# Ordering the second direction's relations by edge count and gathering half of its first block early

**Profile.** The page is one execution under the profiler, slowest core; times in us unless marked ns, Lnnn a source line. Parts: engine busy times, 40 slices in busy tenths (PEclk is TensorE's granted clock), DMA queues, the critical chain, the costliest instruction groups (busy, mean ns, idle before and its releaser), DMA issues.

```text
span 2511.4 us, 43912 instructions
## 1 busy us (share of the span) xinstructions
PE 2044.7 (81%) x9498; PEld 942.3 (38%) x9499; DVE 1804.2 (72%) x4148; ACT 1008.5 (40%) x2131; POOL 1316.7 (52%) x1336
## 2 busy tenths in 40 slices
PE   3699989999999999989999987888776666665277
PEld 2344444444444444444444433333232222221143
DVE  6567887986777777777788867879798555455911
ACT  5545656545444544444344424424244100000422
POOL 1000000005666666666777657777777777776344
PEclk9999999999999999999999999999999788788589
DMA  9333222336877777777888867776777777776654
GB/s 338 117 114 116 101 93 105 109 116 218 243 229 243 232 227 233 230 223 215 272 259 258 251 196 203 202 206 189 207 202 200 238 234 222 232 221 196 220 180 136
DMA packets 213801, 503.87 MB, mean 201 GB/s; under 512 B 29381, under 2 KB 62149, under 8 KB 213570
## 3 DMA queue, kind: packets, MB, share of 16 engines
q0 software_dynamic: 106432, 348.09, 47.6%
q10 hardware_dynamic: 86256, 113.01, 12.8%
q1 hardware_dynamic: 20882, 40.08, 4.5%
HBM read 401.57 MB, written 101.71 MB: 200 GB/s over the span
## 4 chain that ended last, share of the span: by engine, by line
PE 49%; POOL 20%; DVE 12%; issue 10%; DMA 4%; ACT 3%; DVEq 1%; ACTq 1%; SPq 0%; POOLq 0%
POOL gath L406 19%; PE bank L685 15%; PE bank L652 9%; PE bank L654 9%; PE bank L653 9%; PE bank L666 4%; DVE trow L1081 2%; DMA gath<-ffn_rows,wstage 2%; DVE acc L1075 1%; PE bank L635 1%; DVE ohc L1042 1%; DVE gath L911 1%; DVE ohr L1039 1%; DVE mov L1047 1%; DMA gath<-table,gidx 1%
## 5 line engine op out<-in xcount | busy, mean ns | idle before, releaser
L406 POOL DMA_INDIRECT gath<-table,gidx x1252 | 1228.2, 981 | 1016.1 <-DMA table<-trow 534.0
L685 PE MATMUL bank<-gath,oh 128*128 x3112 | 825.9, 403 | 262.8 <-SPq L344 155.2
L1075 DVE SCALAR_TENSOR_TENSOR acc<-bank,ex,acc 128x512 f32 x778 | 583.8, 750 | 252.7 <-PE bank L685 197.7
L685 PEld LDWEIGHTS bank<-gath,oh 128*128 128x128 f16 x3112 | 313.4, 101 | 712.8 <-issue 504.8
L652 PE MATMUL bank<-big 128*128 128x512 f16 x1360 | 518.5, 381 | 24.8 <-ACT bank L508 22.8
L653 PE MATMUL bank<-big 128*128 128x512 f16 x1360 | 517.5, 381 | 0.0
L654 PE MATMUL bank<-big 128*128 128x512 f16 x1360 | 517.5, 380 | 0.0
L508 ACT ACTIVATE bank<-bias,ex 128x512 f32<-128x512 f32 x340 | 234.6, 690 | 319.5 <-DVE trow L1081 215.4
L515 ACT ACTIVATE trow<-bank 128x512 f16<-128x512 f32 x320 | 189.9, 593 | 301.4 <-PE bank L654 298.0
L1081 DVE SCALAR_TENSOR_TENSOR trow<-bank,trow 128x512 f16<-128x512 f32 x320 | 220.1, 688 | 114.9 <-ACT trow L515 111.4
L529 ACT ACTIVATE mov<-ohc,big 128x156 f16<-128x156 f16 (+1 forms) x626 | 213.9, 413 | 197.3 <-DVE ohc L1042 197.3
(11 more groups left out here) (207 smaller groups left out, 1253.6 us busy)
## 6 DMA issues: line engine op xcount, KB each, us to landing
table<-trow ACTq DMA_DIRECT2D x320, 256.0 KB, 2.6
gath<-table,gidx POOLq DMA_INDIRECT x1252, 3.9
big<-in_L_gnn_W_rel SPq DMA_DIRECT2D x16, 1024.0 KB, 6.8
wstage<-in_L_gnn_W_rel ACTq DMA_DIRECT2D x60, 256.0 KB, 3.0
big<-in_L_ffn_W ACTq DMA_DIRECT2D x8, 1024.0 KB, 5.7
ffn_rows<-acc SPq DMA_DIRECT2D x20, 256.0 KB, 2.0
ffn_rows<-trow SPq DMA_DIRECT2D x20, 256.0 KB, 2.0
gath<-in_x SPq DMA_DIRECT2D x19, 256.0 KB, 2.9
```

What stands on the lines that cost most here:

```text
L406: pool.indirect_dma_start(out=gath[:, v * 2 * D:(v + 1) * 2 * D], out_offset=None, in_=table[d].ap(), in_offset=bass.IndirectOffsetOnAxis( ...
L685: mm = nc.tensor.matmul(ps, oh[:, e % HOTS, v * P:(v + 1) * P], gath[:, bass.ds(rows_at + (2 * v + h) * D, D)], start=(v == 0 and h == 0), ...
L1075: V.scalar_tensor_tensor(out=tile, in0=ag[e % 3][:, :], scalar=agg_scale, in1=tile, op0=ALU.mult, op1=ALU.add).then_inc(agg_read, 1)
```

**Timings so far.**

- measured, median of 3: 2514.36 us (2507.0 to 2516.58)
- profiled execution: 2513.19 us, its span 2511.4 us
- TensorE matmul busy: 2044.7 us (81%)
- VectorE busy: 1804.2 us (72%)
- GpSimd busy: 1316.7 us (52%)
- ScalarE busy: 1008.5 us (40%)
- gathers from the tables: 1252, 981 ns each on GpSimd
- shares of the chain that ended last: PE 49%, POOL 20%, DVE 12%, issue 10%, DMA 4%, ACT 3%

**Computes.**

```python
N, E, D, R = 2500, 80000, 512, 8
h_self = y @ W_self.T + b_self                       # y = layernorm(x)
H_all = einsum('rod,nd->rno', W_rel, y) + b_rel      # 2R = 16 relations
msg_to_heads = H_all[rel, tails]
msg_to_tails = H_all[rel + R, heads]
x = x + relu(h_self + segment_sum(msg_to_heads, heads) + segment_sum(msg_to_tails, tails))
# FFN: each row of layernorm(x) is multiplied by one of 8 matrices W[k], k from its first element
x = x + sum_k (mem == k) * (layernorm(x) @ W[k])
```

**Patch.** A count of the edge types over the first block's columns ranks the 8 relations (`order`); the edges' type is replaced by its rank on GpSimd, and the second direction's weights and biases are loaded in that order by a register, so the largest four types come first. The second direction's first block is sorted by 40 bins instead of 20 (ranks 0 to 3, then 4 to 7, 20 node tiles each), which adds 20 entries to it. The first 39 of its 78 pairs wait for four of the eight tables only, and its first 39 entries are summed in the last 16 slots of the projections; the first direction's entries are packed into the slots before those. The projections of the first direction rotate over 4 PSUM banks instead of 2. The FFN fetches into 8 buffers instead of 4, and its loops are unrolled with the register loads ahead of the waits.

```diff
+EARLY = R // 2
+SPLIT = NB
+EARLY_PAIRS = PAIRS[0] // 2
...
-ENTRY_FROM = TILES + 3
-LAST_SLOT = 2 * TILES + ED
-GROUP_SLOTS = [(46, 80), (160, 32), (196, 32), (232, 32), (272, 40), (326, 56), (396, 60), (470, 60)]
-TABLE_SLOTS = [154, 188, 222, 258, 306, 374, 448, 524]
-LIST_SLOTS = [157, 193, 229, 265, 314, 384, 458, 532]
+ENTRY_FROM, ENTRY_TO = TILES + 3, 2 * TILES - 16
+GROUP_SLOTS = [(46, 80), (158, 32), (193, 32), (228, 32), (263, 33), (326, 56), (396, 60), (470, 60)]
+TABLE_SLOTS = [154, 187, 222, 257, 293, 374, 448, 524]
+LIST_SLOTS = [157, 191, 226, 261, 297, 384, 458, 532]
...
-RANK_SLOTS = (23, 44, 111)
+RANK_SLOTS = (23, 44)
+TYPE_SLOT = 30
+RANK2_SLOT, RANK2_SLOTS = 111, 48
...
+def bins(blk):
+
+    return 2 * NT if blk == SPLIT else NT
...
+LATE = ED + EARLY_PAIRS
+LAST_SLOT = 2 * TILES + ALL - LATE
...
+    first, last, e0, e1 = (ENTRY_FROM, ENTRY_TO, 0, ED) if t < ENTRY_TO else (ENTRY_TO, 2 * TILES, ED, LATE)
+    at = max(t - first, 0)
+    return range(e0 + (e1 - e0) * at // (last - first), e0 + (e1 - e0) * max(t + 1 - first, 0) // (last - first))
...
+        pj4 = bank[0:2] + bank[5:7]
...
+        def tile_bank(t):
+
+            return pj4[t % 4] if t < TILES else pj[t % 2]
...
+            after(nc.gpsimd.tensor_scalar(spare[0], e_type[:, 0:EC], 0.0, type_at[:, 0:1], ALU.is_equal, ALU.mult))
+            for r in range(1, R):
+                after(nc.gpsimd.tensor_scalar(spare[1], e_type[:, 0:EC], float(r), type_at[:, r:r + 1], ALU.is_equal,
+                                              ALU.mult))
+                after(nc.gpsimd.tensor_tensor(spare[0], spare[0], spare[1], ALU.add))
+            nc.gpsimd.tensor_copy(e_type[:, 0:EC], spare[0]).then_inc(mapped, 1)
...
                 if k == 0:
-                    for u in range(4):
-                        pool.wait_ge(row_out[u], 16 * (1 + R * ITS * (d + 1)))
+                    tables_stored(R if d == 0 else R + EARLY)
                 for i in range(PAIRS[k]):
-                    gather_pair(pair_base(blk) + i, d)
+                    if blk == 0 and i == 5:
+                        pool.wait_ge(gath_free, 2)
+                    if blk == SPLIT and i == EARLY_PAIRS:
+                        tables_stored(2 * R)
+                    early = blk == SPLIT and i < EARLY_PAIRS
+                    gather_pair(pair_base(blk) + i, table[d].ap()[0:EARLY * NPAD, :] if early else table[d].ap())
...
-            for t in range(4):
+            for t in range(FRING):
                 fetch(t)
             for t in range(FT):
                 send(t)
-                if t + 4 < FT:
-                    fetch(t + 4)
+                if t + FRING < FT:
+                    fetch(t + FRING)
...
+                if R <= w < SELF:
+                    if q == 0:
+                        if w == R:
+                            act.wait_ge(ordered, 1)
+                            act.nop(nofuse=True)
+                        relation[w] = act.value_load(order[0:1, w - R:w - R + 1], min_val=0, max_val=R - 1)
...
-                place = 4 * (pair_base(blk) + i + NT - 1) - tile * 4
+                tile, place = at, 4 * (pair_base(blk) + i + NT - 1) - at * 4
+                if blk == SPLIT:
+                    tile = at % NT
+                    upper = nc.s_assert_within(at - tile, min_val=0, max_val=NT)
+                    place = upper * UPPER_STEP + place
...
+                    if third == 2:
+                        rank_first(0, COLS[0][1], NT + b)
+                        rank_scan(0, NT + b, base + 7)
+                        rank_keep(0, COLS[0][1], base + 8)
```

More of the change, by code:

```diff
@@ L40 @@
 PAIRS = [n // 2 for _, n in COLS]
-ENTRIES = [q + NT - 1 for q in PAIRS]
-PD, ED = sum(PAIRS), sum(ENTRIES)
+PD = sum(PAIRS)
+EARLY = R // 2
+SPLIT = NB
+EARLY_PAIRS = PAIRS[0] // 2
 RING = 9
@@ L67, in pair_base, with bin_base, entries @@
     return PD * (blk // NB) + sum(PAIRS[:blk % NB])
+def bins(blk):
+    return 2 * NT if blk == SPLIT else NT
+def bin_base(blk):
+    return NT * (blk % NB) + (NT if blk > SPLIT else 0)
+def entries(blk):
+    return PAIRS[blk % NB] + bins(blk) - 1
 def entry_base(blk):
-    return ED * (blk // NB) + sum(ENTRIES[:blk % NB])
+    return sum(entries(b) for b in range(blk))
 def entry_block(e):
@@ L82, in group_base @@
     return sum(GROUPS) * (blk // NB) + sum(GROUPS[:blk % NB])
+ED, ALL = entry_base(NB), entry_base(2 * NB)
+ALL_BINS = [sum(bins(NB * d + k) for k in range(NB)) for d in range(2)]
+LATE = ED + EARLY_PAIRS
+LAST_SLOT = 2 * TILES + ALL - LATE
 def slot_entries(t):
     if t >= 2 * TILES:
[L88 to L91, removed]
+        return range(LATE + t - 2 * TILES, min(LATE + t - 2 * TILES + 1, ALL))
+    first, last, e0, e1 = (ENTRY_FROM, ENTRY_TO, 0, ED) if t < ENTRY_TO else (ENTRY_TO, 2 * TILES, ED, LATE)
+    at = max(t - first, 0)
+    return range(e0 + (e1 - e0) * at // (last - first), e0 + (e1 - e0) * max(t + 1 - first, 0) // (last - first))
 def slot_groups(t):
@@ L176, in build @@
         mov = sb("mov", [P, 2, CG, 2 * WIN], F16)
-        loc = sb("loc", [P, 4 * (PD + NT), 2], F16)
+        loc = sb("loc", [P, UPPER + COLS[0][1] + 4 * NT, 2], F16)
+        order = sb("order", [P, R], I32)
         gidx = sb("gidx", [P, 4 * PD], I32)
@@ L197, in build @@
         ones_h = met_h[:, P + 2 * WIN:2 * P + 2 * WIN]
-        part = sb("part", [32, 1], F32)
+        part = sb("part", [64, 1], F32)
         node1 = sb("node1", [P, NT], I32)
@@ L276, in build @@
         counted = sem("counted")
+        prepared = sem("prepared")
+        type_step = sem("type_step")
+        types_in = sem("types_in")
+        types_out = sem("types_out")
+        ordered = sem("ordered")
+        mapped = sem("mapped")
         placed = sem("placed")
@@ L302, in build @@
         f_idx = sem("f_idx")
-        f_got = [sem(f"f_got{i}") for i in range(4)]
+        f_got = [sem(f"f_got{i}") for i in range(FRING)]
         f_tr = sem("f_tr")
@@ L395, in _, with after, gather_pair @@
             nc.gpsimd.iota(node1[:, :], pattern=[[P, NT]], base=1, channel_multiplier=1).then_inc(consts_i, 1)
-            pool.wait_ge(y_ready, NT)
+            done = [0]
+            def after(ins):
+                done[0] += 1
+                ins.then_inc(type_step, 1)
+                pool.wait_ge(type_step, done[0])
+            pool.wait_ge(y_ready, NT)
+            pool.wait_ge(consts, 1)
+            pool.wait_ge(ld_edges, 48)
+            wide = COLS[0][1]
+            for r in range(R):
+                last = nc.gpsimd.tensor_scalar(type_in[:, r, :], e_type[:, 0:wide], float(r), None, ALU.is_equal)
+            last.then_inc(types_in, 1)
+            pool.wait_ge(ordered, 1)
+            pool.wait_ge(prepared, 1)
+            after(nc.gpsimd.tensor_scalar(spare[0], e_type[:, 0:EC], 0.0, type_at[:, 0:1], ALU.is_equal, ALU.mult))
[4 more added lines that the diff above has]
+            nc.gpsimd.tensor_copy(e_type[:, 0:EC], spare[0]).then_inc(mapped, 1)
+            pool.wait_ge(mapped, 1)
             nc.gpsimd.memset(acc[:, :], 0.0).then_inc(acc_zero, 1)
-            def gather_pair(i, d):
+            def gather_pair(i, source):
                 if i >= RING:
@@ L533, in _ @@
             act.wait_ge(banks_set, 1)
-            for t in range(2):
+            for t in range(4):
                 put_bias(t)
@@ L596, in _ @@
                     norm_high(i, u, True)
[L598 to L601, removed]
+            for t in range(FT):
+                act.wait_ge(f_tr, t + 1)
+                if t >= 2:
+                    act.wait_ge(f_mm, t - 1)
+                nc.scalar.copy(fyT[:, t % 2, :], pj[t % 2][:, :].bitcast(F16)).then_inc(f_yT, 1)
         @block.tensor
@@ L623, in _ @@
             pe.wait_ge(yt_lo, NT + 2)
-            for slot in range(2):
-                mm = nc.tensor.matmul(pj[slot][:, :], zeros[:, 0:P], big[:, 0:D], start=True, stop=True)
+            for slot in range(4):
+                mm = nc.tensor.matmul(pj4[slot][:, :], zeros[:, 0:P], big[:, 0:D], start=True, stop=True)
             mm.then_inc(banks_set, 1)
@@ L693, in count_blocks @@
                 for k in range(NB):
-                    small(sm[0:NT, SM_START + k:SM_START + k + 1], cnt[:, k * NT:(k + 1) * NT], ones[:, 0:1])
-                small(sm[:, 0:NB * NT], before[:, :], cnt, stop=False).then_inc(placed, 1)
+                    blk = NB * d + k
+                    b, n = bin_base(blk), bins(blk)
+                    small(sm[0:n, SM_START + k:SM_START + k + 1], cnt[:, b:b + n], ones[:, 0:1])
+                n = ALL_BINS[d]
+                small(sm[:, 0:n], before[:, :], cnt[:, 0:n], stop=False).then_inc(placed, 1)
             def start_bins(d):
@@ L700, in start_bins, with count_types @@
                 for k in range(NB):
[L701 to L704, removed]
+                    blk = NB * d + k
+                    b, n = bin_base(blk), bins(blk)
+                    small(sm[:, b:b + n], met[0:n, k * P:(k + 1) * P], before[0:n, 0:n], start=False)
```

(74 more changed lines are left out.)

233 lines of the change are left out of this document (146 added, 87 removed).

**Effect.** Slower: a run takes 2.6% more time than it did.

The changed kernel took 2576.64 us, the median of 4 runs (2574.3 to 2585.07), against 2515.07 us for the kernel before (4 runs). The ratio is 1.0263 with a 95% interval of 1.0249 to 1.0278; the two medians alone lie 62 us, or 2.4%, apart. The forecast was 2456 us, faster.

What follows compares the result with a forecast made beforehand. TensorE was taken to bound the projections, and gathers the second direction's entries behind them, with entries setting the pace at first. 2514 + 34 + 3 - 62 - 15 - 18 = 2456 us, between 2420 and 2495.

Steps and rivals of the forecast that it cites:

- the 39 entries moved into it: Middle stretch: TensorE pays 0.87 us for each entry moved ahead of 1490 us, 34 us; stretch grows to about 945 us.
- a way to slower: Entries keep 2.1 us each behind the projections, VectorE holds TensorE in the middle stretch, adding 75 us: 2530 us; slower 0.04.
- the further rankings: In the way to slower: 20 more rankings on VectorE help hold TensorE in the middle stretch, part of its 75 us.
- the longer address arithmetic: In the way to slower: on VectorE, with the rankings, it holds TensorE in the middle stretch, part of its 75 us.
- The gain behind the projections: Second direction's entries behind the projections: 78 gathers moved ahead leave 755 to 760 us instead of 820, 62 us saved.
- The gathers' own pace: Behind the projections gathers set the pace, 627 in 820 us, 1.31 us each; the 548 left take 718 us.
- 40 us for that: Behind the projections the first 78 entries left set the pace, not gathers: some 40 us above the gathers' sum.
- The price of the 20 further entries: Splitting the first block's bins adds 20 entries behind the projections, weighed at 2.23 us an entry within the 755 to 760 us.
- The first direction's projections: Four banks in place of two in these projections save 15 us.
- The wait for a bias: First direction's projections: four banks take away most of the 22.1 us that TensorE waits for it, 15 us.
- 3 us on all of this: Longer ranking and the choice of order by count fall into VectorE's slack and cost 3 us.
- The FFN: 126 us for 28 tiles: eight rows in flight and earlier register loads remove 12.4 us fetch waits, part of ScalarE's: 18 us.

**Why the prediction was wrong.**

**The main cause of the outcome is the middle stretch, in which the second direction is projected.** The forecast priced the 39 entries moved into it at TensorE's 0.87 us each, 34 us, and let the stretch grow by nothing else. That step failed. From slot 160 to 319 the stretch grew by 103 us, from 908.9 to 1012.2 us. TensorE's own work is 33 us of this, as priced. The other 71 us are time over that work, which the sum had put at nothing: it rose from 64.4 to 135.0 us. Of these 71 us, 63 fall in slots 163 to 303, and 53 of the 63 in slots with two groups of the list permutation and the slots right behind them.

It is mostly the denser filling of the slots that costs this. The same 389 entries packed into 141 instead of 157 slots, with nothing else changed, made the kernel before 38 us slower (2553.7 us). With the list permutation's groups also moved to their changed slots it was 58 us slower (2573.1 us), and its time over TensorE's work in slots 163 to 303 reached 118.9 of the changed kernel's 125.5 us. In the slots with two groups the order of the queues carries it: VectorE builds the second group's codes at the start of its turn and waits there for TensorE's last work of the slot, with the next one-hots and the adds behind it. With the second group placed behind the slot's adds, and at the end of ScalarE's turn, the changed kernel took 2514.6 us, 62 us less, and the doubled slots' own excess fell from 65 us to nothing.

**That order alone is not the whole of the loss.** The kernel before gains from it too (2476.0 us), so that the change still costs 39 us under it, 23 us of packing among them (2499.2 us for the packed one). What makes the slots behind doubled ones long, 42 us in the changed kernel in either order, stays open. VectorE's turn as a whole is not ruled out there: with the low half of each projected row narrowed from 512 to 32 columns the changed kernel took 2585.1 us, but what VectorE lost in busy time (60 us) came back as queue time ahead of its one-hots (58 us), so its turn was not shorter.

The forecast did name a way to slower in which VectorE holds TensorE in the middle stretch and adds 75 us, at a chance of 0.04. Its size was close to the 71 us. The reasons that it gave carry little of it: the further rankings end at slot 158, ahead of the stretch, and the longer address arithmetic cost 9 us there. Put into the forecast's sum its terms give some 2550 us, not the 2530 us stated.

**The gain behind the projections came out at half.** The forecast expected 62 us from 78 gathers issued early, and the part grew shorter by 31 us. The gathers' own pace was read rightly: from 1832 to 2407 us 437 gathers went out, 1.32 us each. But from 1616 to 1832 us only 117 did, 1.85 us each, because entries set the pace: GpSimd waited 70.3 us for free places in the ring, where it had waited 7.7 us. The forecast had charged 40 us for that, at the old 2.23 us an entry. The first 60 entries took 2.58 us each (1617.0 to 1771.9 us), against 2.43 us for the first 60 in the kernel before, which also waited for their rows. The term that was missing is the longer address arithmetic, which had no price in the sum: a register operation with a remainder, 284 ns, and its 23 ns check precede each one-hot of the split block, where the chain of waits runs through VectorE. Without them, in a kernel that sums the upper half of that block into the wrong tile with the same instructions on data, those 60 entries took 2.22 us each and the kernel 2546.3 us, 30 us less.

The price of the 20 further entries was too low as well: with no early gathers at all the part behind the projections took 895 us, 66 us more than before, this arithmetic included, and the whole 2592.9 us. Against that kernel the early start is worth 16 us net; in the profiled executions it gains 97 us behind the projections and loses 85 us in the denser slots.

**The first direction's projections: 15 us forecast as gain, 20 us measured as loss.** The wait for a bias did fall, from 22.8 to 10.4 us, but 22.6 us of waits of the permutation's matmuls for ScalarE stand in its place: the wait moved. Two single events stand out. The clearing of the accumulator, 8.63 us on GpSimd, was moved from 56.9 us, ahead of the first projection, to 211.4 us, behind the relabelling of the edges, and a VectorE operation of 0.28 us beside it took 7.96 us; the slot there took 8.8 us where it had taken 3.0, and the next 5.3 instead of 3.0. And the rankings, drawn out to slot 158, met the first list tables in slot 155, which took 8.5 us instead of 3.3, TensorE waiting 4.5 us for a table of VectorE's. The forecast had put 3 us on all of this. These two events come to some 13 us of slot time; no run isolated them, and the rest is not told apart. The timeline of the first, GpSimd and VectorE:

```profile
211.41 8.63 POOL L477 MEMSET acc<- 128x10240 f32 x1
...
212.18 7.96 DVE L1041 TENSOR_SCALAR gath<-gath 128x156 f32<-128x156 f32 x1
```

**The FFN was right in size, less so in its terms**: 18 us forecast, and from the last entry to the end 21.2 us measured, with 28 tiles in 103 us instead of 126. Of the 12.4 us of waits for the fetch only 6 us went. Another 9.3 us of waits before TensorE's products, which had no releaser that the profile shows, went too; the register loads moved ahead of the waits would explain them, but no run takes the parts of the FFN change one by one. So the close number is in part luck.

In sum: 34 - 62 - 15 - 18 + 3 = -58 forecast; 103 - 31 + 20 - 21 + 1 = +72 in the profiled spans, 62 in the medians.

**What to carry to other kernels.**

Price work that is moved into a busy stretch by a slot of the same filling there, not by the busy time of the engine that seems to bound it: in the slots with two groups it was the order of the queues that set the length, and an average of 78% busy says nothing of it. In a queue that runs in order put the instruction that waits longest last, behind all that others wait for; this alone, done in VectorE's and ScalarE's queue, made the kernel before 1.5% faster. A start gained on a rate-bound queue lasts only as long as what follows the queue keeps up, so look at the consumer's pace with its new address arithmetic first.

**What the hardware showed that was not expected.**

- A VectorE operation on 128x156 fp32 values with a single tensor input, 0.23 to 0.28 us elsewhere, took 7.96 us beside a GpSimd memset of 8.63 us; it ended 0.1 us behind it (220.14 and 220.04 us). While GpSimd relabelled edges (2.4 us operations), VectorE's scans took up to 1.58 us instead of 0.54. The Trainium skill's "GPSIMD Engine Reference" (Specifications) states that GpSimd's SBUF interfaces are shared with VectorE and contend with its two-port modes and with two SBUF inputs. The trace agrees that VectorE was held up; the memset was not, it took 8.63 us in the kernel before too. There it stood ahead of the projections, and another VectorE operation with a single tensor input, 0.48 us elsewhere, took 5.82 us beside it (60.06 us in that trace). Which mode these operations used is shown by no run.
- A register operation on VectorE that holds a remainder by 20 takes 284 ns, about as long as the 128x256 comparison that it addresses (293 ns), where the earlier address arithmetic took 69 to 75 ns a piece.
- A short operation can cost as much as a long one: with 480 of 512 columns left out the queue's own time between operations rose from 39.7 to 98.1 us in the same slots.
- TensorE stood idle from 577 to 581 us, waiting for VectorE. It was then granted half its clock, 1.2 GHz, for the next 5 us, in which it worked without a pause, mostly on a projection, and the full 2.4 GHz in the 14 us behind them (columns as in the first table of stretches; the last but two is the granted clock):

```profile
577.00:581.00 4.00, 0.00 (x0) 0.00 (x0) 3.76 (x14) 1.78 (x3) 0.00 (x0) 0.77 0.39 132
581.00:586.00 5.00, 4.96 (x13) 2.12 (x14) 4.69 (x9) 1.83 (x3) 0.00 (x0) 0.50 0.17 64
586.00:600.00 14.00, 12.07 (x59) 5.47 (x58) 12.76 (x34) 5.67 (x14) 0.00 (x0) 1.00 0.14 52
```
